# A hybrid attention and expert kernel on one core: a finer begin of the first stage, gathers three tiles ahead in the first expert stage, expert weights copied a step sooner, slots in quarters

## What was changed

- `variances`, `deviations` and `coefficients` work on eight groups of four tiles. Two tables say in which step which group is done (`RAISED` for the power, `SHIFTED` for the coefficients); the variances of groups 1 to 7 stand in steps 0 to 4, group 1 at the begin of step 0, groups 2 and 3 behind `twice_normal` in step 0, group 4 in step 1 and groups 5 to 7 at the end of steps 2 to 4. The DMAs of the input stay as they are.
- GpSimd fills the three iota tables ahead of the first power.
- TensorE runs 12 filler transposes (`KEEP_START`) when its constants are there, ahead of the first sequence; the filler ahead of the 32 products of the routing has 18 in place of 22.
- `oneh_slot` is made in four quarters, and the products wait for each.
- In expert stage 0 the gathers run three tiles ahead; in stage 1 eight, as before.
- ScalarE copies the weights of items 0 and 1 ahead of the loop, and those of item s + 1 at the end of step s, behind the hidden values of item s - 1.
- The vector engine loads its first 32 tile numbers ahead of the loop.

```diff
--- before.py
+++ after.py
@@ -22,7 +22,8 @@
 NT = T + E - 1
-GROUP_STEPS = {0: 1, 2: 2, 4: 3}
+RAISED = {0: (1,), 1: (2, 3), 2: (4,), 3: (5,), 4: (6,), 5: (7,)}
+SHIFTED = {0: (0,), 1: (1,), 2: (2, 3), 3: (4,), 4: (5,), 5: (6,), 6: (7,)}
 TURN, HEAD = 8, 8
@@ -30,8 +31,8 @@
 NEG = -3.0e38
-KEEP_SLOTS, KEEP_ROUTE, KEEP_RANK, KEEP_GATHER, KEEP_STATS = 22, 28, 8, 44, 14
-AHEAD = 8
+KEEP_SLOTS, KEEP_ROUTE, KEEP_RANK, KEEP_GATHER, KEEP_STATS, KEEP_START = 18, 28, 8, 44, 14, 12
+AHEAD = (3, 8)
 MAGIC = 1.5 * 2.0**30
@@ -377,22 +378,22 @@
             pool.memset(mhalf[:, :, :], -0.5).then_inc(c_half, 1)
-            pool.wait_ge(c_half, 1)
-            per = T // 4
-
-            def deviations(g, lo=0, hi=per):
-                cs = slice(g * per + lo, g * per + hi)
-                pool.wait_ge(a_var, g + 1)
-                pool.tensor_tensor(r1[:, :, cs], v1[:, :, cs], mhalf[:, :, lo:hi], ALU.pow).then_inc(a_pow, 1)
-
-            deviations(0, 0, C)
-            deviations(0, C)
             pool.iota(slot_tab[:, :, :], [[-1, P], [0, T]], base=-1, channel_multiplier=0,
...
                       allow_small_or_imprecise_dtypes=True).then_inc(rt["tab"], 1)
+            pool.wait_ge(c_half, 1)
+            per = T // 8
+
+            def deviations(g, lo=0, hi=per):
+                cs = slice(g * per + lo, g * per + hi)
+                pool.wait_ge(a_var, g + 1)
+                pool.tensor_tensor(r1[:, :, cs], v1[:, :, cs], mhalf[:, :, lo:hi], ALU.pow).then_inc(a_pow, 1)
+
+            deviations(0, 0, C)
+            deviations(0, C)
 
@@ -404,8 +405,8 @@
             for st in steps(pool, B, 3, 7, 4, ahead=1):
-                if st.base in GROUP_STEPS and st.on(-1, B):
-                    deviations(GROUP_STEPS[st.base])
+                for g in RAISED.get(st.base, ()):
+                    deviations(g)
                 if st.on(1, B):
@@ -423,8 +424,8 @@
                 pool.wait_ge(rt["idx"], n + 1)
-                for s in range(-AHEAD, NT + 2):
-                    j = s + AHEAD
+                for s in range(-AHEAD[n], NT + 2):
+                    j = s + AHEAD[n]
                     if j < T:
@@ -531,6 +532,7 @@
             pe.wait_ge(ld_c, 48)
+            keep_clock(KEEP_START, bank[7][:, 0:P])
             for st in steps(pe, B, 6, 7, 4, ahead=1):
@@ -607,8 +609,8 @@
                 for c in range(T):
-                    if c % (T // 2) == 0:
-                        pe.wait_ge(rt["slots"], 2 * n + c // (T // 2) + 1)
+                    if c % (T // 4) == 0:
+                        pe.wait_ge(rt["slots"], 4 * n + c // (T // 4) + 1)
                     mm = pe.matmul(bank[1][:, 0:2 * T].rearrange("p (a j) -> p a j", a=2), oneh_slot[:, :, c],
@@ -809,7 +811,7 @@
                     p, q = st.item(1), st.slot(1, 2)
-                    act.wait_ge(a_coef, 4 if st.base > 5 else p // 4 + 1)
+                    act.wait_ge(a_coef, 8 if st.base > 6 else p // 2 + 1)
                     after(act, tails[0]["x"], p - 1)
@@ -849,20 +851,25 @@
                 act.wait_ge(rt["te"], n + 1)
+                expert = []
+
+                def copy_weights(j):
+
+                    if j % LIST == 0:
+                        expert[:] = loaded(mybir.EngineType.Activation, te, j, min(LIST, NT - j), E - 1)
+                    after(act, f["y"], j - 3)
+                    act.activation(w1[j % 4][:, :], WE[:, bass.ds(expert[j % LIST], 1), 0:W1_LEN
+                                                       ].rearrange("p a w -> p (a w)"), ACT.Copy).then_inc(f["w1"], 1)
+
+                copy_weights(0)
+                copy_weights(1)
                 for st in incidences(act, 1):
-                    s = st.base + (0 if isinstance(st.turn, int) else TURN * st.turn)
-                    if s % LIST == 0 and st.on(0, NT):
-                        expert = loaded(mybir.EngineType.Activation, te, s, min(LIST, NT - s), E - 1)
+                    s = st.base
                     if st.on(0, T):
...
                                        ACT.Copy).then_inc(f["xgT"], 1)
-                    if st.on(0, NT):
-                        j = st.item(0)
-                        after(act, f["y"], j - 3)
-                        act.activation(w1[st.slot(0, 4)][:, :], WE[:, bass.ds(expert[s % LIST], 1), 0:W1_LEN
-                                                                  ].rearrange("p a w -> p (a w)"), ACT.Copy).then_inc(f["w1"], 1)
                     if st.on(1, NT):
@@ -871,6 +878,8 @@
                                            bias=w1[st.slot(1, 4)][:, B1_AT + k:B1_AT + k + 1]).then_inc(f["hA"], 1)
+                    if 1 <= s < NT - 1:
+                        copy_weights(s + 1)
 
@@ -1012,7 +1021,7 @@
                 cs = slice(g * per, (g + 1) * per)
-                dve.wait_ge(ld_x[g], 16)
+                dve.wait_ge(ld_x[g // 2], 16)
                 for c in range(g * per, (g + 1) * per):
@@ -1076,12 +1085,10 @@
                 b, r = st.item(0), st.slot(0, 2)
-                if st.base in GROUP_STEPS and st.on(-1, B):
-                    variances(GROUP_STEPS[st.base])
                 if st.base == 0:
-                    coefficients(0)
-                if st.base - 2 in GROUP_STEPS and st.on(-1, B):
-                    coefficients(GROUP_STEPS[st.base - 2])
+                    variances(1)
+                for g in SHIFTED.get(st.base, ()):
+                    coefficients(g)
                 if st.on(2, B):
@@ -1106,6 +1113,9 @@
                     twice_normal(st.item(-1), st.slot(-1, 2))
+                if st.base == 0:
+                    variances(2)
+                    variances(3)
                 if st.on(4, B):
@@ -1116,6 +1126,8 @@
                     dve.tensor_tensor(cm[q][:, :], bank[3][:, 0:D], const("blocks"), ALU.mult).then_inc(a_cm, 1)
+                if st.base == 1:
+                    variances(4)
                 if st.base == B + 1:
@@ -1126,6 +1138,8 @@
                                       xres[q][:, :, :], ALU.add).then_inc(tails[0]["x"], 1)
+                if st.base in (2, 3, 4):
+                    variances(st.base + 3)
 
@@ -1152,9 +1166,9 @@
                                   ALU.mult).then_inc(rt["col"], 1)
-                for g in range(2):
-                    cs = slice(g * T // 2, (g + 1) * T // 2)
-                    dve.tensor_tensor(oneh_slot[:, :, cs], slot_tab[:, :, cs], place[:, cs].unsqueeze(1).to_broadcast([P, P, T // 2]),
+                for g in range(4):
+                    cs = slice(g * T // 4, (g + 1) * T // 4)
+                    dve.tensor_tensor(oneh_slot[:, :, cs], slot_tab[:, :, cs], place[:, cs].unsqueeze(1).to_broadcast([P, P, T // 4]),
                                       ALU.is_equal).then_inc(rt["slots"], 1)
@@ -1181,9 +1195,11 @@
                 dve.wait_ge(rt["mask"], 2 * n + (2 if n == 0 else 1))
+                dve.wait_ge(rt["te"], n + 1)
+                tile = loaded(mybir.EngineType.DVE, ti, 0, LIST, T - 1)
                 for st in incidences(dve, 2):
-                    s = st.base + (0 if isinstance(st.turn, int) else TURN * st.turn)
-                    if (s - 2) % LIST == 0 and st.on(2, NT):
+                    s = st.base
+                    if s - 2 == LIST:
                         tile = loaded(mybir.EngineType.DVE, ti, s - 2, min(LIST, NT - (s - 2)), T - 1)
```

More of the change, by code:

```diff
@@ L379, in _ @@
             pool.memset(mhalf[:, :, :], -0.5).then_inc(c_half, 1)
+            pool.iota(slot_tab[:, :, :], [[-1, P], [0, T]], base=-1, channel_multiplier=0,
+                      allow_small_or_imprecise_dtypes=True).then_inc(rt["tab"], 1)
+            pool.iota(tile_tab[:, :, :], [[1, T], [0, T]], base=0, channel_multiplier=0,
+                      allow_small_or_imprecise_dtypes=True).then_inc(rt["tab"], 1)
+            pool.iota(col128[:, :], [[P, T]], base=0, channel_multiplier=0,
+                      allow_small_or_imprecise_dtypes=True).then_inc(rt["tab"], 1)
             pool.wait_ge(c_half, 1)
-            per = T // 4
+            per = T // 8
             def deviations(g, lo=0, hi=per):
@@ L389, in _ @@
             deviations(0, C)
-            pool.iota(slot_tab[:, :, :], [[-1, P], [0, T]], base=-1, channel_multiplier=0,
-                      allow_small_or_imprecise_dtypes=True).then_inc(rt["tab"], 1)
-            pool.iota(tile_tab[:, :, :], [[1, T], [0, T]], base=0, channel_multiplier=0,
-                      allow_small_or_imprecise_dtypes=True).then_inc(rt["tab"], 1)
-            pool.iota(col128[:, :], [[P, T]], base=0, channel_multiplier=0,
-                      allow_small_or_imprecise_dtypes=True).then_inc(rt["tab"], 1)
             def rstd(t, vpe, mv, rs, b, r):
```

## What the kernel has to compute

```python
x = x + _L0_attn_a_ref(_layernorm(x), gamma, beta, w_qkv, w_out, b_out)   # k softmaxed over the rows
x = x + _L0_ffn_ref(_layernorm(x), Wr, br, W1, b1, W2, b2)
x = x + _L0_attn_b_ref(_layernorm(x), ...)                                # top 32 of 256 keys by an index score
x = x + _L0_ffn_ref(_layernorm(x), Wr, br, W1, b1, W2, b2)

def _L0_attn_a_ref(x, gamma, beta, w_qkv, w_out, b_out):
    xn = (x - mean) / jnp.sqrt(var + EPS) * gamma + beta
    q, k, v = jnp.split(jnp.einsum('bnc,ck->bnk', xn, w_qkv), 3, axis=2)   # 4 heads of 32
    q = q * DIM_HEAD ** (-0.5)
    k = jax.nn.softmax(k, axis=1)
    context = jnp.einsum('bnhd,bnhe->bhde', k, v)
    out = jnp.einsum('bhde,bnhd->bnhe', context, q).reshape(b, n, 128)
    return jnp.einsum('bnk,kc->bnc', out, w_out) + b_out + x

def _L0_ffn_ref(x, Wr, br, W1, b1, W2, b2):
    probs = jax.nn.softmax(xt @ Wr + br, axis=-1)
    gate, idx = jnp.max(probs, axis=-1), jnp.argmax(probs, axis=-1)        # one of 8 experts for each row
    h1 = jnp.maximum(jnp.einsum('th,ehf->etf', xt, W1) + b1[:, None, :], 0.0)
    ye = jnp.einsum('etf,efh->eth', h1, W2) + b2[:, None, :]
    y = jnp.einsum('te,eth->th', one_hot(idx), ye) * gate[:, None]
```

## Where the time went without the edit

| what | us |
|---|---|
| three runs | 527.59, 532.79, 532.92 (median 532.79) |
| the profiled execution: its time | 529.25 |
| its span, from the first to the last instruction | 527.4 |
| TensorE busy, weight loads busy | 439.6, 388.3 |
| vector engine, ScalarE, GpSimd busy | 370.9, 334.8, 286.2 |

### Its profile

One profiled execution on the slowest core, in us unless ns is written; L12 is line 12 of the kernel. 1 busy time (PEld: TensorE's weight loads), 2 busy tenths in 40 slices (PEclk: granted clock), 3 DMA queues, 4 the chain that ended last, 5 costly groups with the idle time before them and its releaser, 6 DMA issues.

```text
span 527.4 us, 11612 instructions
## 1 busy us (share of the span) xinstructions
PE 439.6 (83%) x3031; PEld 388.3 (74%) x3031; DVE 370.9 (70%) x1517; ACT 334.8 (63%) x918; POOL 286.2 (54%) x329
## 2 busy tenths in 40 slices
PE   2689997949999997899989999999679487878991
PEld 1579886849999985677767777777559486867891
DVE  5789987616666641899999999999957064443661
ACT  1458872027767635999999999999410265444660
POOL 4763442264440016998888888886201734566452
PEclk9989997788999999999999999999666889788996
DMA  8932233032331111011111211120020421212010
GB/s 240 328 111 75 62 91 72 21 100 57 101 102 41 37 37 27 10 36 38 30 32 36 55 33 30 32 52 21 21 41 12 105 56 47 60 52 72 31 37 20
DMA packets 45210, 32.42 MB, mean 61 GB/s; under 512 B 13664, under 2 KB 39648, under 8 KB 45152
## 3 DMA queue, kind: packets, MB, share of 16 engines
q1 hardware_dynamic: 40032, 19.11, 13.0%
q0 software_dynamic: 5120, 12.62, 9.3%
HBM read 19.10 MB, written 12.62 MB: 60 GB/s over the span
## 4 chain that ended last, share of the span: by engine, by line
PE 39%; DVE 29%; issue 14%; ACT 4%; POOL 3%; another core or an unknown queue 2%; DMA 1%; DVEq 1%; POOLq 0%; ACTq 0%; SPq 0%
PE bank L654 14%; PE bank L644 13%; DVE wk L1359 8%; DVE m L1356 7%; PE bank L520 2%; DVE wk L1300 2%; PE bank L635 2%; PE bank L612 2%; DVE wk L1306 1%; DVE xf L1287 1%; DVE X L1275 1%; PE bank L685 1%; DVE stat L1236 1%; DVE lg L1314 1%
## 5 line engine op out<-in xcount | busy, mean ns | idle before, releaser
L654 PE MATMUL bank<-WE,hT 128*128 x624 | 88.8, 288 | 20.6 <-DVE hT L1201 13.0
L431 POOL DMA_INDIRECT big<-rows,gidx x64 | 61.4, 959 | 68.8 <-DVE gidx L1172 26.6
L654 PEld LDWEIGHTS bank<-WE,hT 128*128 128x128 f32 x624 | 81.0, 203 | 22.9 <-issue 22.9
L644 PE MATMUL bank<-X,w 128*128 x624 | 87.9, 286 | 8.3 <-ACT X L859 5.8
L644 PEld LDWEIGHTS bank<-X,w 128*128 128x128 f32 x624 | 79.8, 200 | 11.6 <-issue 11.6
L1201 DVE TENSOR_SCALAR hT<-bank,w 128x128 f32<-128x128 f32 x156 | 47.6, 346 | 49.3 <-issue 15.6
L859 ACT ACTIVATE X<-bank 128x128 f32<-128x128 f32 x64 | 17.8, 278 | 82.2 <-PE bank L635 53.1
L685 PE MATMUL bank<-xbT,WB 128*128 128x256 f32 x224 | 56.4, 392 | 8.8 <-ACT iq L912 8.2
L872 ACT ACTIVATE hT<-bank,w 128x128 f32<-128x128 f32 x156 | 48.5, 365 | 17.4 <-PE bank L644 13.0
L864 ACT ACTIVATE w<-WE 128x644 f32 x78 | 57.3, 735 | 1.6 <-DVE big L1213 1.1
L451 POOL DMA_INDIRECT X<-x,pidx x32 | 33.1, 1034 | 45.2 <-DMA x<-big 37.4
(11 more groups left out here) (162 smaller groups left out, 994.3 us busy)
## 6 DMA issues: line engine op xcount, KB each, us to landing
WE<-w_experts SPq DMA_DIRECT2D x2, 2048.0 KB, 12.2
rows<-xf SPq DMA_DIRECT2D x32, 128.0 KB, 2.3
rows<-X SPq DMA_DIRECT2D x32, 128.0 KB, 2.8
X<-x SPq DMA_DIRECT2D x4, 512.0 KB, 6.3
x<-big SPq DMA_DIRECT2D x32, 64.0 KB, 1.5
big<-rows,gidx POOLq DMA_INDIRECT x64
WB<-w_idx SPq DMA_DIRECT2D x1, 640.0 KB, 5.4
WE<-b SPq DMA_DIRECT2D x1, 512.0 KB, 12.0
```

Source lines behind the costliest of these rows:

```text
L431: pool.indirect_dma_start(xg[:, j, :], None, rows_dram[n], bass.IndirectOffsetOnAxis(ap=gidx[:, j:j + 1], axis=0)).then_inc(f["g"][j % G_R ...
L644: mm = pe.matmul(bank[r + 2 * (k // 2)][:, k % 2 * P:(k % 2 + 1) * P], w1[st.slot(1, 4)][:, k * P:(k + 1) * P], moving, start=True, stop=True)
L654: mm = pe.matmul(bank[4 + r][:, 0:D], hT[r][:, k, :], WE[:, bass.ds(expert[(s - 2) % EXPERTS], 1), W2_AT + k * D:W2_AT + (k + 1) * D].rear ...
```

## A guess before measuring

TensorE was busy 83% of the span, with standstills at the begin of the first stage and of both expert stages. Terms -4.0 - 1.3 - 7.5 - 1.5 = -14.3 from 531.0 gave 516.7 us; range 508 to 526.

## On the chip

Run time went down by 3.0%.

| | before | after |
|---|---|---|
| median of the runs timed side by side, us | 532.79 (527.59 to 532.92) | 515.75 (513.31 to 518.79) |
| the profiled execution: time, span | 529.25, 527.4 | 514.39, 512.6 |
| mean granted clock | 0.921 | 0.936 |

The ratio is 0.9703 with a 95% interval of 0.9633 to 0.9773: 2.3% to 3.7% faster. The forecast of 516.7 stands 1 us from the median. The executions of before lie 5.3 us apart: the medians differ by 17.0 us, the two profiled executions by 14.9 (14.8 in the span), and the sum was 14.3, taken from 531.0. So that the forecast comes within 1 us is partly luck.

A forecast was written before the change was run, and what follows sets the result against it.

The forecast's parts named there:

- Three ahead, -7.5: First expert stage: gathers three tiles ahead shorten the series and its standstill; -7.5 us, ends -5.0 and -8.8.
- The reading of the standstill: Begin of both expert stages: TensorE's signals are seen late while GpSimd issues indirect transfers back to back.
- this edit is what lets the -8.0 be had: First expert stage: the vector engine's 32 loads (1.86 us), left in place, would be late next; moving them allows -8.0 us.
- The later the longer the series: Expert stages: delay in seeing TensorE's signals grows with the gather series; backlog clears 1 to 2 us after its end.
- the second hidden tile: Sign in the first expert stage: vector engine starts it less than 3 us after TensorE's products; 5 us would refute.
- The standstill rival: Expert stage begin: the standstill has another cause and stays, three ahead gives nothing; sum -6.8, 524.2 us; chance 0.15.
- the rival of late gathers: First expert stage: with three ahead TensorE waits for each tile, about 558 us; chance 0.03 (above 540).
- the second normalisation: Sign in the first stage: it comes near 12 us in place of 16.
- First stage, -4.0: Kernel's first stage: iotas ahead of the first power, four-tile groups and filler together give -4.0 us, ends -2.5 and -5.0.
- The term of 4.57 us for the iotas: First stage: the vector engine's short operation of 4.74 us, held by GpSimd's iota, falls to 0.17 us.
- Slots, -1.3: Both routings: slots in quarters let products start earlier, -0.7 and -0.6 us; ends -0.6 and -1.5.
- Copies, -1.5: Mostly second expert stage and both stages' ends: weights copied a step sooner spare TensorE waits; -1.5 us, ends 0 and -4.

The follow-up runs named there:

- e3: The changed kernel with twelve tiles ahead in expert stage 0 in place of three: 529.66 us (before beside it 529.03).
- e4: The changed kernel with eight tiles ahead in expert stage 0, each gather there waiting until the one two before has landed: 510.54 us (before beside it 529.03).
- e5: The changed kernel with eight tiles ahead in expert stage 0, gathering rows of 128 numbers there, not 257: 531.19 us (before beside it 532.12).
- f4: The changed kernel, eight ahead in expert stage 0, with GpSimd filling two tiles before every second of gathers three to eleven: 530.84 us (before beside it 534.34).
- e2: The kernel before with three tiles ahead in expert stage 0 and nothing else changed: 519.05 us, ratio 0.9823 to before.
- e1: The changed kernel with eight tiles ahead in both expert stages: 524.11 us, ratio 0.9906 to before.
- e7: The kernel before with only the three iotas put ahead of the first power: 525.91 us (before beside it 532.12).
- e8: The changed kernel with weight copies at their old place, which also put the expert-number loads behind the first transposed tile: 521.73 us, ratio 0.9807 to before.
- f3: f1 with the weight copies at their old place, expert-number loads left ahead of the loop: 513.12 us, ratio 0.9615 to before.
- f1: The changed kernel, eight tiles ahead in both expert stages, each gather waiting until the one two before has landed: 511.07 us, ratio 0.9602 to before.

## Review

### Why the prediction was right, and where not

*Three ahead, -7.5; measured -7.8.* The reading of the standstill held: e3, e4, e5 and f4 each moved it with the series, whatever the bytes, the engine's business or the place in the program. The step that failed is "this edit is what lets the -8.0 be had", of the vector engine's loads: e2 has the whole gain without it. The loads hide in the delay that three ahead leaves (3.25 us in after), and would be late only if that too were gone. "The later the longer the series" holds for the signals behind the second hidden tile, not for that tile itself (4.39 us in e1, 4.46 in e3). The series ended earlier than the sum had it (106.13, 8.8 us after the first gather, for 10): the eighth gather was held by the very signal that was late, so GpSimd paused after seven.

The working misnames a tile: 112.3, which it gives to the third tile's second products, is 11.0 us after the first gather, and it is the second tile's that start there in after (108.41, 11.1 us). Two steps of 1.9 us later come the fourth's, at 116, as the working has it.

The standstill rival is dead, and so is the rival of late gathers: from the third tile on TensorE goes a tile per 1.9 us (110.40, 112.29, 114.19 in the timeline). Of the other signs, the first power (6.45 for 6.5) came as named, the second normalisation (12.77 for 12) and the products behind the slots (0.83 us for 0.6) nearly; the second hidden tile started 3.02 us after TensorE's products, at the edge of the 3 named.

*First stage, -4.0; measured -3.4.* The term of 4.57 us for the iotas is the main one, as e7 shows. Its size is less sure than one pair of executions makes it look: before and e2 have the scan at 88.68 and 87.28, the nine executions with the new first stage at 85.4 in the mean, 2.6 us less than those two; both lie within the ends given, -2.5 and -5.0. Of the small terms around it, the filler was given 0 to 1.2 us of cost and half a microsecond of gain by the clock; in after it cost 1.55 at the begin and made the first pairs no faster, in e4 it made them faster. The groups of four were to cost 1.0 us; what they cost can't be seen beside the 0.88 us that they bring forward.

*Slots, -1.3; measured -1.1*, 0.6 and 0.5 in the two routings. In the second this repeats: from its scan to the first gather all profiled executions with halves take 12.39 to 12.44 us, those with quarters 11.87 to 11.92. No run has the quarters without the shorter filler.

*Copies, -1.5; not settled.* The profile shows -2.5 in the second expert stage, but kernels with the new copies and the same series at its begin took 119.0, 119.0, 120.9, 121.1, 122.3, 125.4 and 125.5 us there, those with the old ones 121.4, 121.5 and 121.7, and e8 122.8. So the -2.5 is within the spread, and that the sum came out so close is luck to that amount. Only f3 against f1 speaks for the copies, and not clear of the noise.

The order of sizes was right: one stall at a stage's begin gave more than half, and the routine edits the rest.

### What to carry to other kernels

A wait that ends when another engine falls silent may be caused by that engine's activity, even if no semaphore joins the two: look for what stops at the moment at which several engines go on, then move that and see whether the wait moves with it. In this kernel a long series of indirect transfers from GpSimd did not go beside a pipeline that lives on TensorE's signals; a pause after each pair cost nothing where GpSimd had slack (stage A 84.8 us for 86.4), and where it had none (f1), the series came back later. Fewer transfers might help there; this was not tried. When a sum of several terms comes out right, test the terms: here one edit was not needed, one term could not be measured, and the gain put down to the filler was not there in after. And where a stage varies by 3 us from execution to execution, one pair of profiles does not size a term of 1 us.

### What was not expected of the hardware

TensorE's signals are seen late by ScalarE, the vector engine and GpSimd while GpSimd issues indirect transfers back to back; ScalarE stood idle for up to 13.55 us (e3), while ScalarE's own signal to TensorE came within 0.03 us (108.38 to 108.41 in after). Halving the bytes changes nothing (7.30 for 7.29 us), pauses of 0.8 to 1.4 us after every second transfer bring the second hidden tile's wait down to 0.54 us (e4). What the issue of these transfers and TensorE's signals have in common was not found out; that the lateness lies in the signal and not in the products themselves rests on TensorE's recorded starts and ends, which are partly modelled.

Statistics on the vector engine ran beside an iota of GpSimd without delay (0.87 us for four, as later without iota), a short operation behind them was held until the second iota had ended.
